# A four-layer graph network: the output stage of the last layer as one block over groups of four row blocks

## The edit

The separate blocks of the output stage and `store_output` are replaced by one block. VectorE divides the sums group by group (four windows each, seven groups, the last of one window), straight into `h_nodes`. TensorE transposes a group ahead, writes loop product and bias product (a matrix of ones times a tile whose first row is the bias) of the group into PSUM, and then the product of each window with the four bases. ScalarE copies the turned sums out, writes the first base's term and applies Relu one window later. VectorE adds the three other bases and the loop and bias sum from PSUM. GpSimd adds the result to the features. SyncE sends the rows of each group when they are ready: six transfers of four windows and one of the last 53 rows. The bias is loaded into one row of a cleared tile instead of being broadcast.

```diff
--- before.py
+++ after.py
@@ -1965,42 +1965,6 @@
-def typed_projections(nc, c, basis, coef, jobs):
...
-                    nc.tensor.matmul(c.banks[n % 8], c.h_t[:, w * P:(w + 1) * P], basis[k][:].rearrange("i b o -> i (b o)"),
-                                     start=True, stop=True).then_inc(projected, 1)
...
-                        term, by = in_bank(c.banks[n % 8], b, D), coef[:, w, k, b:b + 1]
-                        if b == 0:
-                            dve.wait_ge(projected, n + 1)
-                            last = nc.vector.tensor_scalar(to[:, w, :], term, by, None, ALU.mult)
-                        else:
-                            dve.wait_ge(base_added, after_base(w, b - 1, m))
-                            last = nc.vector.scalar_tensor_tensor(to[:, w, :], term, by, to[:, w, :], ALU.mult, ALU.add)
-                        last.then_inc(base_added, 1)
...
@@ -2137,13 +2101,13 @@
             sp.wait_ge(rows_out[1], 16 * (WINDOWS // 2))
 
 
-def layer3(nc, c, a):
+def layer3(nc, c, a, out):
     with ExitStack() as st:
         def sb(name, shape, dt=F32):
             return st.enter_context(nc.sbuf_tensor(unique(c, name), shape, dt))
         basis_out = sb("basis_out", [D, BASES, D])
         loop_w = sb("loop_w", [D, D])
-        bias = sb("bias", [P, D])
+        bias = sb("bias_row", [P, D])
         c.h_t = sb("h_t", [D, N_PAD])
         with ExitStack() as inner:
             def sbi(name, shape, dt=F32):
@@ -2163,7 +2127,7 @@
 
                     @block.gpsimd
                     def _(pool):
-                        for t in blocks:
+                        for t in (*blocks, bias):
                             nc.gpsimd.memset(t[:], 0.0).then_inc(cleared, 1)
 
                     @block.sync
@@ -2173,8 +2137,8 @@
                         sp.dma_start(pri[:].rearrange("p t h -> p (t h)"),
                                      a["L3_gnn_relation_pri"].rearrange("t h -> (t h)").partition_broadcast(P)).then_inc(loaded, 16)
                         sp.dma_start(loop_w[:], a["L3_gnn_loop_weight"]).then_inc(loaded, 16)
-                        sp.dma_start(bias[:], a["L3_gnn_bias"].partition_broadcast(P)).then_inc(loaded, 16)
-                        sp.wait_ge(cleared, 2)
+                        sp.wait_ge(cleared, 3)
+                        sp.dma_start(bias[0:1, :], a["L3_gnn_bias"].rearrange("(p d) -> p d", p=1)).then_inc(loaded, 16)
                         hd = D // H8
                         for to, source in zip(blocks, (a["L3_gnn_relation_att"], a["L3_gnn_relation_msg"])):
                             for h in range(H8):
@@ -2200,46 +2164,121 @@
                 typed_tables(nc, c, basis, blocks, parts)
             c.acc = sbi("acc", [P, WINDOWS, D + 2 * H8])
             attention_hgt(nc, c, c.typed_table, parts)
-            with ExitStack() as fin:
-                hgt_output(nc, c, fin, [None, None, None, basis_out], c.coef, loop_w, bias)
-
-def hgt_output(nc, c, fin, basis, coef, loop_w, bias):
-
-    rden = fin.enter_context(nc.sbuf_tensor(unique(c, "rden"), [P, WINDOWS, H8], F32))
-    loop_term = fin.enter_context(nc.sbuf_tensor(unique(c, "loop_term"), [P, WINDOWS, D], F32))
-    project(nc, c, loop_w[:], D, loop_term)
-    with semaphore(nc, c, "vec_done") as vec_done, nc.Block() as block:
+            hgt_output(nc, c, basis_out, loop_w, bias, out)
+
+def hgt_output(nc, c, basis, loop_w, bias, out):
+
+
+    groups = [(w, min(w + 4, WINDOWS)) for w in range(0, WINDOWS, 4)]
+    with ExitStack() as st:
+        def sb(name, shape, dt=F32):
+            return st.enter_context(nc.sbuf_tensor(unique(c, name), shape, dt))
+
+        def sem(name):
+            return st.enter_context(semaphore(nc, c, name))
+
+        rden = sb("rden", [P, WINDOWS, H8])
+        agg_t = sb("agg_t", [D, N_PAD])
+        scaled, turned, agg_t_ready = sem("scaled"), sem("agg_turned"), sem("agg_t_ready")
+        projected, first_term, summed = sem("projected"), sem("first_term"), sem("terms_summed")
+        cut, x_ready, out_stored, vec_done = sem("cut"), sem("x_ready"), sem("out_stored"), sem("vec_done")
+        block = st.enter_context(nc.Block())
+        turn_banks, base_banks, loop_banks = c.banks[0:2], c.banks[2:5], c.banks[5:7]
+        terms = c.wide_a
+
+        def loop_bank(w):
+            return in_bank(loop_banks[(w // 4) % 2], w % 4, D)
+
+        @block.tensor
+        def _(pe):
+            def turn(g):
+                w0, w1 = groups[g]
+                pe.wait_ge(scaled, g + 1)
+                if g >= 2:
+                    pe.wait_ge(agg_t_ready, g - 1)
+                for w in range(w0, w1):
+                    last = nc.tensor.transpose(in_bank(turn_banks[g % 2], w - w0, P), c.h[:, w, :], c.ident[:])
+                last.then_inc(turned, 1)
+
+            turn(0)
+            for g, (w0, w1) in enumerate(groups):
+                if g + 1 < len(groups):
+                    turn(g + 1)
+                if g >= 2:
+                    pe.wait_ge(summed, BASES * groups[g - 2][1])
+                for w in range(w0, w1):
+                    nc.tensor.matmul(loop_bank(w), c.h_t[:, w * P:(w + 1) * P], loop_w[:], start=True, stop=False)
+                    nc.tensor.matmul(loop_bank(w), c.ones[:], bias[:], start=False, stop=True)
+                pe.wait_ge(agg_t_ready, g + 1)
+                for w in range(w0, w1):
+                    if w >= 3:
+                        pe.wait_ge(summed, BASES * (w - 2))
+                    nc.tensor.matmul(base_banks[w % 3], agg_t[:, w * P:(w + 1) * P], basis[:].rearrange("i b o -> i (b o)"),
+                                     start=True, stop=True).then_inc(projected, 1)
+
+        @block.scalar
+        def _(act):
+            def copy(g):
+                w0, w1 = groups[g]
+                act.wait_ge(turned, g + 1)
+                nc.scalar.copy(agg_t[:, w0 * P:w1 * P], turn_banks[g % 2][:, 0:(w1 - w0) * P]).then_inc(agg_t_ready, 1)
+
+            copy(0)
+            for g, (w0, w1) in enumerate(groups):
+                if g + 1 < len(groups):
+                    copy(g + 1)
+                for w in range(w0, w1):
+                    act.wait_ge(projected, w + 1)
+                    nc.scalar.activation(terms[:, w, :], in_bank(base_banks[w % 3], 0, D), ACT.Copy,
+                                         scale=c.coef[:, w, 3, 0:1]).then_inc(first_term, 1)
+                    if w:
+                        act.wait_ge(summed, BASES * w)
+                        nc.scalar.activation(terms[:, w - 1, :], terms[:, w - 1, :], ACT.Relu).then_inc(cut, 1)
+            act.wait_ge(summed, BASES * WINDOWS)
+            nc.scalar.activation(terms[:, WINDOWS - 1, :], terms[:, WINDOWS - 1, :], ACT.Relu).then_inc(cut, 1)
+
         @block.vector
         def _(dve):
             chain = Chain(dve, vec_done)
-
             chain(nc.vector.tensor_single_scalar(rden[:], c.acc[:, :, D:D + H8], 1e-30, ALU.max))
             chain(nc.vector.reciprocal(rden[:], rden[:]))
-            scale_heads(nc, chain, c.acc[:, :, 0:D], rden, H8)
-            chain(nc.vector.tensor_copy(c.h[:], c.acc[:, :, 0:D]))
-    transpose_windows(nc, c, c.h, c.h_t)
-    typed_projections(nc, c, basis, coef, [(3, c.wide_a)])
-    with semaphore(nc, c, "vec_done") as vec_done, nc.Block() as block:
-        @block.vector
-        def _(dve):
-            chain = Chain(dve, vec_done)
-            o = c.wide_a
-            chain(nc.vector.tensor_tensor(o[:], o[:], loop_term[:], ALU.add))
-            chain(nc.vector.tensor_tensor(o[:], o[:], bias[:].unsqueeze(1).to_broadcast([P, WINDOWS, D]), ALU.add))
-            chain(nc.vector.scalar_tensor_tensor(c.x[:], o[:], 0.0, c.x[:], ALU.max, ALU.add))
-
-
-def store_output(nc, c, out):
-    with semaphore(nc, c, "out_stored") as out_stored, nc.Block() as block:
+            for w0, w1 in groups:
+                nc.vector.tensor_tensor(c.h[:, w0:w1, :].rearrange("p w (h k) -> p w h k", h=H8),
+                                        c.acc[:, w0:w1, 0:D].rearrange("p w (h k) -> p w h k", h=H8),
+                                        rden[:, w0:w1, :].unsqueeze(3).to_broadcast([P, w1 - w0, H8, D // H8]),
+                                        ALU.mult).then_inc(scaled, 1)
+            for w in range(WINDOWS):
+                dve.wait_ge(first_term, w + 1)
+                for b in range(1, BASES):
+                    if b > 1:
+                        dve.wait_ge(summed, BASES * w + b - 1)
+                    nc.vector.scalar_tensor_tensor(terms[:, w, :], in_bank(base_banks[w % 3], b, D), c.coef[:, w, 3, b:b + 1],
+                                                   terms[:, w, :], ALU.mult, ALU.add).then_inc(summed, 1)
+                dve.wait_ge(summed, BASES * w + BASES - 1)
+                nc.vector.tensor_tensor(terms[:, w, :], terms[:, w, :], loop_bank(w), ALU.add).then_inc(summed, 1)
+
+        @block.gpsimd
+        def _(pool):
+            for w in range(WINDOWS):
+                pool.wait_ge(cut, w + 1)
```

(36 more changed lines are left out.)

## The program it belongs to

```python
def _decomp(x, nt, w_comp, w_basis):
    T = w_comp.shape[0]
    W = (w_comp @ w_basis).reshape(T, x.shape[-1], -1)
    h_all = jnp.einsum('ni,tio->tno', x, W)
    return h_all[nt, jnp.arange(x.shape[0])]
...
# _L3_gnn_ref, N = 3125 nodes, E = 50000 edges, 128 features, 8 heads, 8 node types, 4 bases
    m = jax.ops.segment_max(e, dst, num_segments=n)
    ex = jnp.exp(e - m[dst])
    denom = jax.ops.segment_sum(ex, dst, num_segments=n)
    a = ex / denom[dst]
    vt = jnp.einsum('nhi,thij->tnhj', v, relation_msg)[edge_type, src]
    agg = jax.ops.segment_sum(a[..., None] * vt, dst, num_segments=n)
    agg = agg.reshape(n, DH)
    out = _decomp(agg, node_type, w_comp_a, w_basis_a)
    out = out + node_feat @ loop_weight + bias
    return jax.nn.relu(out)
...
    h = jnp.maximum(_layernorm(x, axis=-1), 0.0)
    x = x + _L3_gnn_ref(h, node_type_8, src, dst, edge_type_8, ...)
    return x
```

## The kernel as it stood

| what | value |
| --- | --- |
| time, median of three runs | 3279.5 us (3271.85 to 3285.49) |
| the profiled execution, its own time | 3279.03 us |
| its span in the profile | 3277.2 us |
| mean granted TensorE clock | 0.734 of full |
| TensorE matmul (PE) busy | 2007.1 us, 61% |
| VectorE (DVE) busy | 1991.5 us, 61% |
| ScalarE (ACT) busy | 647.4 us, 20% |
| GpSimd (POOL) busy | 1633.4 us, 50% |
| DMA | 443.13 MB, mean 135 GB/s |
| last sum of the edge pass ends | at 3195.1 us |

### Profiler output for the unedited kernel

How to read it: one execution, slowest core, us unless ns; L and a number is a source line. 1 busy time by engine, 2 the same in 40 slices (tenths; PEclk the granted TensorE clock), 3 DMA queues, 4 the chain that set the end, 5 groups by cost and what they waited for, 6 DMA issues and landing times. The chain is left out here.

```text
span 3277.2 us, 50407 instructions
## 1 busy us (share of the span) xinstructions
PE 2007.1 (61%) x14885; PEld 1582.5 (48%) x14885; DVE 1991.5 (61%) x4751; ACT 647.4 (20%) x1544; POOL 1633.4 (50%) x1676
## 2 busy tenths in 40 slices
PE   3399898998875460936864426174439435575654
PEld 2277676676643350835754325164425224454542
DVE  5455777877776721845876505254588426687876
ACT  0211553627374110000000200000007311111101
POOL 0077545453400057777750377777710377777700
PEclk9699999999996655555555556576669656687887
DMA  1277666665523052745640235364524645565530
GB/s 34 87 216 219 173 175 166 171 169 147 152 71 103 3 156 54 219 110 157 176 132 35 73 88 153 77 173 124 136 64 196 230 145 156 176 193 173 179 126 20
DMA packets 348353, 443.13 MB, mean 135 GB/s; under 512 B 50485, under 2 KB 262691, under 8 KB 344131
## 3 DMA queue, kind: packets, MB, share of 16 engines
q1 hardware_dynamic: 281538, 274.50, 27.1%
q0 software_dynamic: 66560, 165.39, 19.5%
HBM read 330.30 MB, written 109.40 MB: 134 GB/s over the span
## 5 line engine op out<-in xcount | busy, mean ns | idle before, releaser
L763 POOL DMA_INDIRECT rows<-gat_table,idx_src x832 | 816.9, 982 | 467.5 <-issue 246.8
L1240 POOL DMA_INDIRECT rows<-rel_src_table,idx_src x416 | 403.2, 969 | 479.3 <-DMA stash<-rows 213.6
L713 DVE TENSOR_TENSOR acc<-acc,psum 128x136 f32 (+1 forms) x1248 | 370.4, 297 | 169.0 <-DVE acc L713 45.4
L691 PE MATMUL psum<-rows,wide_a 128*128 128x136 f32 x1664 | 365.9, 387 | 51.4 <-issue 27.0
L691 PEld LDWEIGHTS psum<-rows,wide_a 128*128 128x128 f32 x1664 | 317.3, 276 | 62.9 <-issue 34.1
L915 POOL DMA_INDIRECT x_nodes<-typed_table,idx_typed x212 | 204.4, 964 | 215.5 <-DMA h_t_spill<-h_t 151.2
L870 PE MATMUL psum<-dst_parts,onehot_t 128*128 x2496 | 253.5, 178 | 33.1 <-issue 15.9
L586 PE MATMUL psum<-ident,h_nodes 128*104 128x128 f32 (+3 forms) x80 | 19.8, 414 | 403.0 <-DVE h_nodes L844 388.9
L1330 DVE TENSOR_TENSOR acc<-acc,psum 128x344 f32 x416 | 211.8, 509 | 81.2 <-PE psum L1415 56.8
L837 DVE TENSOR_TENSOR h_nodes<-rows,psum 128x128 f32<-128x128 f32 (+4 forms) x16 | 7.8, 520 | 410.2 <-DMA rows<-gat_table,idx_src 410.2
L870 PEld LDWEIGHTS psum<-dst_parts,onehot_t 128*128 128x128 bf16 x2496 | 213.5, 104 | 87.2 <-issue 40.2
(11 more groups left out here) (396 smaller groups left out, 3704.1 us busy)
## 6 DMA issues: line engine op xcount, KB each, us to landing
wide_a<-hot_rows SPq DMA_DIRECT2D x208, 256.0 KB
stash<-rows SPq DMA_DIRECT2D x104, 256.0 KB
loaded<-stash SPq DMA_DIRECT2D x104, 256.0 KB
hot_rows<-wide_a SPq DMA_DIRECT2D x104, 256.0 KB
onehot_t<-hot_t_rows SPq DMA_DIRECT2D x208, 128.0 KB
typed_table<-ring SPq DMA_DIRECT2D x25, 1024.0 KB, 3.9
edge_row<-dst_rows SPq DMA_DIRECT2D x104, 128.0 KB
edge_row<-relation_rows SPq DMA_DIRECT2D x104, 128.0 KB
```

What stands on the lines that cost most here:

```text
L691: last = nc.tensor.matmul(f.stages[n % len(f.stages)][:, (u % 2) * f.width:(u % 2 + 1) * f.width], f.onehot[:, q % HOT_RING, u, :], f.valu ...
L713: nc.vector.tensor_tensor(c.acc[:, windows[u], :], c.acc[:, windows[u], :], f.stages[n % len(f.stages)][:, (u % 2) * f.width:(u % 2 + 1) * ...
L763: nc.gpsimd.indirect_dma_start(out=rows[:, q % GAT_RING, u, 0:GAT_ROW], out_offset=None, in_=table[:, :], in_offset=bass.IndirectOffsetOnA ...
L1240: nc.gpsimd.indirect_dma_start(out=f.rows[:, r, u, :], out_offset=None, in_=table[:, :], in_offset=bass.IndirectOffsetOnAxis(ap=c.idx_src[ ...
```

## Timing with the edit

The edit saved 1.0% of the run time.

| | before | after |
| --- | --- | --- |
| median of six runs | 3282.48 us (3271.85 to 3285.49) | 3248.69 us (3241.25 to 3254.31) |
| span of the profiled execution | 3277.2 us | 3247.4 us |
| last sum of the edge pass to the end | 82.1 us | 50.6 us |

The ratio of the times is 0.9899, 95% interval 0.988 to 0.9917: the kernel became 1.0% faster.

What follows compares the result with a forecast made beforehand. VectorE was to pace the output stage, with TensorE slightly slower per block: fill 8 + pipeline 37.5 + Relu and add 1.3 + last transfer 5.5 = 52.3 us against 82.1, giving 3249.5 us, 8 times in 10 between 3240 and 3260.

Steps and rivals of the forecast that it cites:

- The pipeline: Output stage, 34 row-block paces: VectorE's four operations per row block, 35.5 us, plus 2 us for TensorE, 37.5 us.
- its 1.42 us per row block: VectorE in the pipeline: four operations per row block keep the old base stage's pitch of 1.42 us, 35.5 us in all.
- The 2 us added: Pipeline: TensorE's work per row block, some 1.55 us, is slightly more than VectorE's, so 2 us are added.
- The fill: Start of the output block: start and reciprocal 2.2 us, first scale 0.6, TensorE work to first base product some 5: 8 us.
- The tail: End of the output block: Relu and GpSimd add of 128 columns 1.3 us, last small transfer 5.5 us.
- The way to the other side: Pipeline: TensorE stays at half clock, 3.1 us per block, 78 us, about 3290 us in all; chance 3 in 100.
- What was expected to stay: Everything ahead of the output stage: unchanged; one more memset and a bias load behind it cost under 1 us, if anything.

## Afterwards

### Why the prediction was right, and where its terms were not

The forecast was 3249.5 us, from 52.3 us for the output stage in place of 82.1. Measured were 3248.69 us in the median, against 3282.48 before, and 50.6 us for the stage. The direction, the size and the mechanism held: separate stages became one pipeline paced by VectorE. Several of its terms were off and partly cancel. That the time came within 0.8 us of the forecast is luck. The forecast took 30 us off a median of 3279.5 us over three runs, the median over six runs was 3282.48, and the fall was 33.8 us, of which the stage gives 31.5. The other 2.3 us are not explained; single times of either kernel spread over 13 us.

**The main cause.** The output stage of the last layer went from 82.1 to 50.6 us; the rest of the kernel did not become faster. The kernel before ran it as separate stages with 8.4 us for the loop term, 15.4 for division, copy and transposes, 37.0 for the bases, 10.6 for three wide VectorE operations and 10.7 for the store. Undoing parts of the change shows what each is worth: with the first term, Relu and residual put back on VectorE the stage took 13.2 us more, with loop and bias products in a block of their own 7.2 us more, with the store put back behind the last add 6.7 us more, of which 6.0 us are the store and 0.7 us a lower TensorE clock in the fill. With all three undone it took 82.5 us, as before the change, some 2 us of them owed to a lower TensorE clock in the loop and bias products, and the kernel took 3283.14 us beside 3283.93 us. So the gain is both work moved off VectorE, which sets the pace, and TensorE products and a store that run under it. Neither alone explains it: without the offload 18.3 of the 31.5 us remained.

**The pipeline** was put at 37.5 us and took 37.3 us, by two errors that cancel, so this near hit is luck. VectorE was said to keep its 1.42 us per row block. It needs 1.36 us, since the fourth operation, an add of 0.287 us, is shorter than the multiplication of 0.342 us that it replaces: 34.0 us instead of 35.5. The 2 us added on the ground that TensorE's work per row block (put at 1.55 us) is slightly more than VectorE's were 3.3 us (37.3 - 34.0), and that ground accounts for under a third of them. By the trace a base product takes 0.86 us (two instructions in the run of six that took 2.74 us, 0.43 us apart), loop and bias product together 0.45 and a transpose 0.11 (put at 0.2): 1.42 us. For a group of four row blocks TensorE thus needs 5.66 us and VectorE 5.43, yet VectorE's groups started 6.14 us apart. What cost the rest is the order: all eight loop and bias products of a group stand in one burst of 1.8 us, behind the transposes, and three PSUM banks of base products do not last VectorE through it. It started four groups 0.70 to 0.72 us late and another 0.38 us, 3.2 us of the 3.3. With a fourth bank for the base products and the same work the groups started 5.66 us apart, TensorE had no idle gap, and the 25 row blocks took 34.9 us. So 2.3 us were the banks, and 0.9 us of what was left were TensorE's total, the term that the forecast had in mind. With the loop and bias products taken out of the pipeline it took 34.2 us, VectorE's own pace.

**The fill** was put at 8 us and took 8.4 us: 2.2 us to the end of the reciprocal, 0.7 for the first scaling, 5.5 from the first transpose to VectorE's first base operation. The granted clock in it was 0.80.

**The tail** was put at 6.8 us (1.3 for Relu and add, 5.5 for the last transfer) and took 4.95: 0.9 us from VectorE's last operation to the end of GpSimd's add, 4.1 us from there to the end. The 5.5 us were the 10.7 us of the kernel before less 5.2 us for the bulk of the store, and both parts were read wrongly. These are the last operation and the first transfer of the kernel before, and the same two of the new block with one store at its end:

```profile
3262.95 3.49 DVE L2229 SCALAR_TENSOR_TENSOR x_nodes<-wide_a,x_nodes 128x3200 f32<-128x3200 f32 x1
3268.47 0.39 SPq L2237 DMA_DIRECT2D out<-x_nodes  x1
```

```profile
3237.20 0.45 POOL L2264 TENSOR_TENSOR x_nodes<-x_nodes,wide_a 128x128 f32<-128x128 f32 x1 [0.90 <-ACT wide_a L2238]
3237.67 0.39 SPq L2270 DMA_DIRECT2D out<-x_nodes  x1
```

In the kernel before the engines met and the semaphores were cleared ahead of the store, and the transfer was issued 2.0 us behind the last operation, with 8.7 us to go. In the new kernel the semaphores are cleared behind the store. With one store at the end it was issued at once and 10.0 us were left, so this order saved only 0.7 us in all (10.76 against 10.05 us behind the last operation). And the bulk was worth 6.0 us, not 5.2; the DMA share of 0.53 in the 10.7 us already makes 5.7. By both, 10.76 - 0.7 - 6.0 gives the 4.1 us.

**The way to the other side**, TensorE at the half clock all through the pipeline, did not come: the granted clock was 1.00 over the 37.3 us, with TensorE busy 33.1 us of them. It had been 0.89 over the base stage of the kernel before, with TensorE busy 24.1 of 37.0 us. The Trainium skill, in "TensorE: Matmul & The Clock Gate" (the section on the HAM clock gate), has TensorE at full rate while it is kept busy and at half after idling; the trace agrees: 0.50 in the stage of wide VectorE operations, where TensorE did nothing, and 1.00 in the dense pipeline. No run here held the pipeline at the low clock.

**What was expected to stay** did. The additional memset and the bias load behind it did not delay the last layer: from its first memset to the last sum it took 758.7 us, against 759.3 before.

### What to carry to other kernels

A row of stages that each keep one engine busy is priced by the engine that then sets the pace: take the pitch of its operations times their number, add fill and tail, and price each operation by its own form (0.287 us for an add, 0.342 us for a scaling of the same size), not by the mean of the old loop. Averages of the other engines are not enough: look at the longest burst that stands between two pieces of work for the pacing engine, and compare it with what the buffers hold; here a fourth PSUM bank gave 2.3 us. Behind that the totals count: with four banks TensorE's 1.42 us per row block set the pace, not VectorE's 1.36. And judge a change of some us in a kernel of 3.2 ms by the stage it touches, since a run with its store put back behind the last add, 6.7 us worse in the stage, had the whole time of the kernel without that edit (3249.46 and 3248.69 us).

### What the runs showed of the hardware

GpSimd's add of two tiles [128, 128] in float32 took 0.454 us, where VectorE did Relu and the same add in one operation in 0.291 us, 1.56 times faster. The Trainium skill, in "GPSIMD Engine Reference", section "Elementwise — side-by-side cycle accounting", has GpSimd's add at 1.96 times VectorE's for 2048 columns, and it advises VectorE for such work. The trace agrees that GpSimd is slower, by less at this size. At 3200 columns it agrees in size too: such an add elsewhere in the kernel took 6.94 us on GpSimd, and the wide adds of the kernel before took 3.49 us on VectorE, 1.99 times faster. The slower engine did no harm here, as each add lay under a pitch of 1.36 us that VectorE had no room in. No run moved this add alone back to VectorE; together with Relu and the first base's term it cost 13.2 us there.

VectorE's base operations took 0.349 us with GpSimd's adds beside them and 0.351 us without them, and their first input is in PSUM. An operation of VectorE with both inputs in SBUF never lay over a GpSimd add in these runs, so for that pair they show nothing.

Of one and the same block, loop and bias products of 25 row blocks with ScalarE's copies, two executions took 12.34 us at a granted clock of 1.00 and 14.95 us at 0.81.
